# Loading an expert's index behind a slot's gate and up products, and spreading the scalings of rows over the first shared half

**Profile.** One profiled execution on the slowest core, in us unless ns is written; L12 is line 12 of the kernel. 1 busy time (PEld: TensorE's weight loads), 2 busy tenths in 40 slices (PEclk: granted clock), 3 DMA queues, 4 the chain that ended last, 5 costly groups with the idle time before them and its releaser, 6 DMA issues.

```text
span 1004.1 us, 16425 instructions
## 1 busy us (share of the span) xinstructions
PE 913.6 (91%) x5430; PEld 794.5 (79%) x5431; DVE 488.3 (49%) x1007; ACT 383.5 (38%) x747; POOL 459.6 (46%) x427
## 2 busy tenths in 40 slices
PE   4898998999999999996999997986899999999998
PEld 3786877787787878885989996775778788888887
DVE  6547654333333335548899874572333333332343
ACT  1134232333333333444677664221233333333331
POOL 3305670124242108837989881775020333320783
PEclk9999999999999999997999996997999999999999
DMA  8845472355455217411001015546134454421557
GB/s 273 272 147 200 161 273 90 106 178 175 170 178 178 90 43 142 64 22 22 1 24 41 22 43 200 189 142 239 69 116 165 151 207 166 160 71 38 106 91 187
DMA packets 75676, 130.85 MB, mean 130 GB/s; under 512 B 6650, under 2 KB 67716, under 8 KB 71268
## 3 DMA queue, kind: packets, MB, share of 16 engines
q0 software_dynamic: 18688, 74.33, 24.6%
q1 hardware_dynamic: 56932, 55.75, 17.5%
HBM read 93.74 MB, written 36.32 MB: 130 GB/s over the span
## 4 chain that ended last, share of the span: by engine, by line
PE 75%; DMA 9%; DVE 7%; issue 4%; POOL 2%; ACT 1%; SPq 1%; DVEq 0%; ACTq 0%; POOLq 0%
PE bank L350 21%; PE bank L351 20%; PE bank L352 20%; DMA rows<-xn_kept 4%; PE bank L425 4%; PE bank L532 3%; DMA rows<-xs_sorted 3%; PE bank L417 3%; PE bank L501 2%; POOL xs_sorted L1438 1%; DVE v L1164 1%; DVE rows L1083 1%; DMA xn_kept<-xg 1%; DMA xs_sorted<-rows,pos 1%; DVE stats L956 1%
## 5 line engine op out<-in xcount | busy, mean ns | idle before, releaser
L350 PE MATMUL bank<-wr_hi,xT_hi 128*128 x312 | 132.1, 423 | 20.4 <-issue 17.9
L1495 POOL DMA_INDIRECT acc<-ys_sorted,pos x64 | 102.3, 1599 | 76.6 <-DMA ys_sorted<-rows 43.0
L1471 POOL TENSOR_TENSOR wr_lo<-wr_raw,wr_hi 128x3072 fp32r<-128x3072 f32 x14 | 95.2, 6801 | 89.3 <-DMA wr_hi<-w_routed 89.3
L1121 DVE TENSOR_TENSOR hf<-sg,bank 128x512 f32<-128x512 f32 x78 | 53.6, 687 | 160.1 <-PE bank L352 160.1
L351 PE MATMUL bank<-wr_hi,xT_lo 128*128 x312 | 124.4, 399 | 0.0
L352 PE MATMUL bank<-wr_lo,xT_hi 128*128 x312 | 124.3, 398 | 0.0
L945 DVE TENSOR_TENSOR hT_lo<-bank,hT_hi 128x512 fp32r<-128x512 f32 x78 | 53.9, 691 | 124.3 <-ACT hT_hi L716 124.3
L350 PE MATMUL bank<-xT_hi,ws_hi 128*128 128x512 f32 x256 | 103.7, 405 | 10.2 <-DVE hf L1043 7.4
L351 PE MATMUL bank<-xT_hi,ws_lo 128*128 128x512 f32 x256 | 102.6, 401 | 0.0
L352 PE MATMUL bank<-xT_lo,ws_hi 128*128 128x512 f32 x256 | 102.2, 399 | 0.0
L716 ACT ACTIVATE xT_hi<-bank 128x256 fp32r<-128x256 f32 (+1 forms) x126 | 56.0, 463 | 111.6 <-PE bank L501 91.3
(11 more groups left out here) (236 smaller groups left out, 2279.1 us busy)
## 6 DMA issues: line engine op xcount, KB each, us to landing
wr_raw<-w_routed POOLq DMA_DIRECT2D x16, 1536.0 KB, 7.1
wr_hi<-w_routed POOLq DMA_DIRECT2D x16, 1536.0 KB, 7.7
rows<-xs_sorted SPq DMA_DIRECT2D x78, 128.0 KB, 2.2
ys_sorted<-rows SPq DMA_DIRECT2D x78, 128.0 KB, 1.7
xn_kept<-xg SPq DMA_DIRECT2D x16, 512.0 KB, 3.1
xg<-xn_kept SPq DMA_DIRECT2D x16, 512.0 KB, 4.4
rows<-xn_kept SPq DMA_DIRECT2D x16, 512.0 KB, 4.6
acc<-x SPq DMA_DIRECT2D x8, 512.0 KB, 7.6
```

The source lines that it names most:

```text
L350: pe.matmul(o, a_hi, b_hi, start=start, stop=False, skip_group_check=True)
L1121: dve.tensor_tensor(hf[:, 0, :], sg[:, 0, :], MU[:, :], ALU.mult).then_inc(s_mh, 1)
L1471: pool.tensor_tensor(wr_lo[:, e % 2, :], wr_raw[:, :], f32(wr_hi[:, e % 2, :]), ALU.subtract).then_inc(s_wl, 1)
L1495: pool.indirect_dma_start(out=acc[:, tt, :], out_offset=None, in_=ys_dram, in_offset=bass.IndirectOffsetOnAxis(ap=pos[:, tt:tt + 1], axis= ...
```

**Timings so far.**

| what | before |
|---|---|
| median of 3 runs | 997.29 us (990.5 to 1005.11) |
| the profiled execution | 1006.31 us |
| its span in the profile | 1004.1 us |
| mean granted TensorE clock | 0.975 |
| TensorE busy | 913.6 us (91%) |
| VectorE busy | 488.3 us (49%) |
| ScalarE busy | 383.5 us (38%) |
| GpSimd busy | 459.6 us (46%) |

**Computes.**

```python
shared_out = _swiglu(x, shared_gate, shared_up, shared_down)
logits = x @ gate_w.T
top_id = jnp.argmax(logits, axis=-1)
score = jax.nn.sigmoid(jnp.max(logits, axis=-1))
xs = x * score[:, None]
def body(acc, ws):
    wg, wu, wd, e = ws
    xe = jnp.where((top_id == e)[:, None], xs, 0.0)
    return (acc + _swiglu(xe, wg, wu, wd), None)
...
x = x + 0.5 * ffn(layernorm(x)); x = x + attn(layernorm(x)); x = x + 0.5 * ffn(layernorm(x))
```

**Modification.** In the routed slots the index of slot s + 1 is loaded between the gate and up products of slot s and the transposes behind them; before, the index of slot s was loaded directly ahead of its own gate and up products. Several rounds now form one run (one round, three passes of a loop over three rounds, then the last three rounds), and the index of the slot before is loaded again once a run, where it was loaded once a round. In the first shared half the scalings of the eight row groups are ahead of other blocks of the shared groups: SCALED lists, for each shared group, block: row groups; FB stands for the place behind the last block.

```diff
-            def routed_body(L, i, first=False, last=False):
-                if not first:
-                    prev = expert_of(i * RING - 1)[1]
-                for j in range(RING):
-                    s = i * RING + j
-                    e, par = expert_of(s)
-                    m_gate_up(L, s, e, par)
-                    if not (last and j == RING - 1):
-                        m_transpose(L, s + 1, (j + 1) % RING, i + (j + 1) // RING)
-                    if not (first and j == 0):
-                        m_down(L, s - 1, prev)
-                    m_transpose_h(L, s)
-                    prev = par
+            def routed_run(L, i0, count, first=False, last=False):
+
+                prev = None if first else expert_of(i0 * RING - 1)[1]
+                now = expert_of(i0 * RING)
+                for a in range(count):
+                    for j in range(RING):
+                        i, s = i0 + a, (i0 + a) * RING + j
+                        end = a == count - 1 and j == RING - 1
+                        m_gate_up(L, s, *now)
+                        following = None if end else expert_of(s + 1)
+                        if not (last and end):
+                            m_transpose(L, s + 1, (j + 1) % RING, i + (j + 1) // RING)
+                        if prev is not None:
+                            m_down(L, s - 1, prev)
+                        m_transpose_h(L, s)
+                        prev, now = now[1], following
                 if last:
-                    m_down(L, i * RING + RING - 1, prev)
+                    m_down(L, (i0 + count) * RING - 1, prev)
...
                 m_transpose(L, 0, 0, 0)
-                routed_body(L, 0, first=True)
-
-                rounds, each = NS // RING - 2, 3
-                with pe.Fori(0, rounds // each) as h:
-                    for a in range(each):
-                        routed_body(L, each * h + (a + 1))
-                for i in range(rounds // each * each, rounds):
-                    routed_body(L, i + 1)
-                routed_body(L, NS // RING - 1, last=True)
-
+                routed_run(L, 0, 1, first=True)
+
+                rounds, each = NS // RING - 1, 3
+                loops = (rounds - 1) // each
+                with pe.Fori(0, loops) as h:
+                    routed_run(L, each * h + 1, each)
+                routed_run(L, loops * each + 1, rounds - loops * each, last=True)
...
-            SCALED = [{0: (0, 1), FB: (2,)}, {1: (3,), 3: (4,), FB: (5,)}, {1: (6,), 3: (7,)}]
+            SCALED = [{2: (0,), 3: (1,)}, {0: (2,), 2: (3,)}, {0: (4,), 2: (5,)}, {0: (6,), 2: (7,)}]
```

**After the run.** Run time went down by 3.6%.

The changed kernel takes 962.72 us (961.29 to 965.23, ten runs) against 1002.05 us (990.5 to 1005.24, ten runs) of the kernel before beside it. The ratio is 0.9638, with a 95% interval of 0.9598 to 0.9679: by the ratio some 36 us faster. The kernel before spreads over 16 us from run to run, and its profiled execution (1006.31 us) lies at the upper end; so the two traces differ by more, 1004.1 to 961.3 us, than the times do.

What follows compares the result with a forecast made beforehand. TensorE was taken to bound the kernel in the routed slots and first shared halves; 10 us from index loads plus 10 from scalings less 2 counted back made 18 us, giving 979 us, between 966 and 992 us.

Steps and rivals of the forecast that it cites:

- both places: The routed slots and the first shared halves: TensorE was said to bound the kernel in both, with 10 us to gain in each.
- 10 of 16 us: First shared halves: scalings 8 or 9 us apart should take away about 10 of 16 us of TensorE's idle time.
- three stretches of some 20 us: First shared halves: stretches of 19 and 20 us with TensorE idle for 3.7, 3.6 and 8.8 us, mostly behind scalings awaiting rows.
- that clock: First shared halves: TensorE's clock, read as 0.91, 1.00 and 0.88 in the three stretches.
- first stretch: First shared halves: TensorE idle for 3.7 us at a clock of 0.91, put mostly down to scalings that wait for rows.
- can come again: Second layer: the slow load, 14.29 us at worst, might recur; covered with the last scaling's move by 2 us counted back.
- sixteen gaps of 0.65 us: Routed slots, both layers: gaps where two indices are loaded in a row go, taking 10 us off the path.
- 2 us were counted back for the last scatters: End of the shared half: later scatters and slot loads may delay the first slot; 2 us with the slow load's return.
- The way to a slower kernel: Routed slots: TensorE's sequencer not running ahead, 68 loads adding 44 us, about 1023 us; chance 0.05 for slower by over 2%.

**Why the prediction was wrong.**

It forecast 979 us (966 to 992) and the kernel takes 962.72 us: the direction and both places were right, the size was about half (18 us forecast, some 36 us measured).

**The main cause of the gain is the new places of the scalings.** With them alone the kernel took 974.55 us, 0.9733 of the kernel before, about 27 us; in the traces both first shared halves fell to 75.2 us, from 82.5 and 93.7 us. The index loads alone gave 988.36 us, 0.987 or about 13 us. Together that would be 40 us, and 36 us were measured; the intervals of half a per cent on each ratio cover the difference. The kernel before wanders too much for a closer split: against its median beside these two, 994.0 us, they gave 19.5 and 5.6 us. The three changed kernels are steadier (2.4 to 4 us from run to run): the new places on top of the index loads took the time from 988.36 to 962.72 us, 25.6 us, and the index loads on top of the new places from 974.55 to 962.72 us, 11.8 us.

**The step that failed: the shared halves were sized at 10 of 16 us.** The prediction took the idle time of TensorE from three stretches of some 20 us, 16 us in all, and left more than a third of it standing. The two halves as a whole held 23.6 us of idle time before and 5.0 us after. And idle time wasn't all: TensorE's busy time for the same products fell by 7.9 us. About 6 us of that are the clock (an estimate: TensorE was busy at half the clock for 17.6 us of the two halves before and 5.2 us after, and half of the difference is lost), and the rest stays open. In the second layer the clock granted was 0.89 in the half before, and it was 0.65 on the mean in the 8 us behind the longest standstill (12 us in which TensorE was busy for 3.8 us), most of them at 0.50, the lower of its two levels; after, the half had 0.96. The prediction read that clock and gave it no price. Idle time and busy time together fell by 26.5 us in the traces, where 10 us were forecast; with the new places alone the two halves gave 25.8 us. The prediction also put the idle time mostly down to scalings that wait for their rows. For 2.6 of the 3.7 us in its first stretch that was wrong: there TensorE waited behind eight scalings in a row that had their rows and took 4.2 us.

**What stood behind the longest standstill was an order of two transfers.** In the second layer of the profiled execution the load of row group 7 (512 KB) was asked for 0.2 to 0.8 us behind 3 MB of weights and took 14.3 us, and VectorE waited 11.9 us for it with the gate and up products' results of the shared part behind it; TensorE stood for 9.4 us. Ahead of the weights it took 3.9 us. Two kernels with the same scalings as before show the price: the half was 93.2 us with the load behind the weights and 81.4 us with it 0.06 us ahead of them. Moving only the scalings of row groups 5 to 7 put it ahead, by 1.3 us, and gave 81.4 us as well. Before, the eight scatters of groups 4 and 5 ran without a pause, and the load, which waits for the last of them to land, went out 4.5 us after that scatter began; the weights go out 3.7 us after it, so that was too late (in the run with the load ahead it was 3.6 us). With the new places there is a pause between the two groups, the load goes out 2.6 us after the last scatter began, and the weights 3.9 us after it. The prediction had the slow load as a thing that "can come again"; that the new places take it away was not in it. So the 12 us are the price in an execution that has the slow load, and how many executions of the kernel before have it isn't known, as the others left no trace: in the time, moving only these scalings gave 0.7%, some 7 us. That the race is also why the kernel before spreads over 16 us was only argued. For it speaks that with one index load a round less the executions fell into two groups some 10 us apart, and that the changed kernel and the one with only the last three moved, which have the load ahead, lie within 4 and 5.5 us; against it, that with the weights fetched one group later, and the load ahead too, they still spread over 10 us.

**The rest, 5.5 to 6.2 us a half,** is the density of the early scalings: with only the last three moved the halves were 80.7 and 81.4 us, with all moved 75.2 us, and the times were 988.06 and 974.55 us. With only the last three moved, the trace shows TensorE waiting for VectorE twice a half. The first wait, 2.8 and 2.5 us, is behind the eight scalings of row groups 0 and 1, which stand in a row ahead of the first block's product and took 4.2 and 3.1 us. The second, 1.7 and 1.9 us, is behind the four of row group 4: they waited 2.0 and 2.5 us for their rows and then took 3.5 and 3.2 us instead of 1.1 us, beside a cut of expert 0's weights on GpSimd (2.4 us). With all moved the first is 0.6 us and the second is gone. The other 2 us a half are busy time of TensorE, 74.2 and 75.1 us against 72.3 and 73.0 us, at a granted clock of 0.98 and 0.93 against 1.00 and 0.96.

**The routed slots: the mechanism held, the size was 10 for 15 us.** The prediction counted sixteen gaps of 0.65 us. The gap as the profile shows it begins at the modelled end of the transposes; from start to start a round's end fell from 1.25 us to 0.35 us, 0.9 us each, and the other slots gained 0.1 to 0.2 us because their load now passes behind queued products. That makes 20.2 us, of which some was given back: faster slots wait for their own rows, 4.5 and 3.5 us a layer where it was 0.6 and 0.5 us. Of the two halves of that edit the reload once a run is the larger: alone, with each slot's load still ahead of its products, it gave routed stages of 205.1 and 205.2 us, against 213.3 and 212.1 us before and 204.0 and 205.3 us with both. Some 1.5 us a layer of its gain are luck: in that trace the first slot's products ran at the full clock, in the two it is compared with at half of it. Without that the load behind the products would be worth some 2 us a layer (an estimate).

The Trainium skill, "DMA: Bandwidth & Descriptors", section "Latency and other measured facts", puts the floor of a `tensor_load` at about 600 ns; that the load of the index is such a load is taken for granted here. The trace agrees in size: one load and its arithmetic more at a round's end made that step 0.75 us longer (1.25 against 0.5 us).

**What was right.** 2 us were counted back for the last scatters, and the first slot did wait for its rows, 1.8 and 0.9 us; as TensorE had stood there for 0.8 us a layer before, it cost some 1 us. The other fear behind these 2 us, the slow load of the second layer, did not come. The way to a slower kernel, a sequencer that doesn't run ahead, did not come: the step to the next gate product is 0.35 us with the load behind the products.

**What to carry to other kernels.**

When a stage on the critical path has idle time, size it from the whole stage, and price the slower clock that follows a standstill too: here it was about 6 of 26.5 us (an estimate). Look for a small transfer that is needed soon and is issued within a microsecond of a large one that isn't: which of them goes first was worth 12 us in an execution, and moving the work that feeds the small one settled it, where delaying the large one only moved its follow-up work into another collision. A register load that costs an engine 0.75 us where it stands can go behind products already queued, and one that only repeats a known value can go altogether.

**What the runs showed of the hardware.**

A cut on VectorE that reads two tensors of SBUF (0.69 us) stood still for as long as a subtraction on GpSimd ran beside it: 7.02 us beside 6.74 us, and two of them 7.82 us beside 6.82 us; in the first layer of the kernel before one took 4.55 us. VectorE's operations with a PSUM input kept their time: in the kernel after, the additions of the down products (out<-bank,acc, two of them) took 1.41 us at 149.74 us beside such a subtraction (146.94 to 153.71 us) and 1.41 us at 133.08 us with none beside them. The Trainium skill, "SBUF — State Buffer", section "SBUF: two separate sides", says that GpSimd and VectorE share a pair of ports as an exclusive lock for a whole instruction, and that a VectorE operation with two SBUF inputs takes part in it against a GpSimd operation that reads SBUF. These traces agree. With the weights of expert 1 fetched one or two row groups later, in the kernel before, the cut of them ran into a cut of VectorE in both layers, and the shared halves took 86.6 to 88.5 us.

A load of 512 KB on one queue took 3.9 us when issued 0.06 us ahead of 3 MB on another, and 14.2 us when issued 0.8 us behind the first and 0.2 us behind the second half of them.
